# Reordering VectorE's additions, 40 gather columns and earlier register loads in a graph network on one core

## The edit

It does these things:

- VectorE's additions of a group's chunk sums (`add_chunk`) stand at the start of a slot and between the other operations of the slot; before, they stood together after them. In layer 1 they lie around the one-hot, the product with the relations and its reduction, in layer 2 around the four weighted one-hots.
- The gather ring of layers 1 and 2 has 40 columns, not 32. The memory comes from the edge tables of the first stage, which are moved into the arena that the ring shares. The ring places are computed by a division through a multiplication and a shift, and in another place (`keep_order`, before the permutation; it was `place_table`, after it).
- TensorE loads the four ring places of a group into registers ahead of its waits.
- The slots of the last two node tiles in layer 1 are two earlier (`T1`). `finish_order` for attention stands at slot 101 of layer 2, not 105. In attention the scores stand last in the slot, and a tile's end is one slot earlier (`T3`).
- The table of relations compares 16-bit numbers with 16-bit numbers.

```diff
@@ -83,20 +83,23 @@
 
 
     NCOL = -(-E // P)
-    RING = 32
+    RING = 40
     DUE = [-(-((k + 1) * E // TILES // P + k + 1) // 4) for k in range(TILES)]
     COLUMN = [min(NCOL - 1, j - max(k for k in range(TILES) if k * E // TILES // P + k <= j)) for j in range(CHUNKS)]
     assert NCOL - 1 + LAST < USED <= CHUNKS and NCOL > RING
 
+    INVERSE = (1 << 16) // RING + 1
+    assert all(c * INVERSE >> 16 == c // RING for c in range(CHUNKS))
     def landings(c, layer):
         return layer * len(range(c % RING, NCOL, RING)) + c // RING + 1
 
 
     DUE3 = [-(-((k + 1) * USED // LAST) // 4) for k in range(LAST)] + [-(-USED // 4)]
-    T1 = [d + 4 for d in DUE[:-2]] + [DUE[-1] + 2, DUE[-1] + 6]
+    T1 = [d + 4 for d in DUE]
     T2 = [d + 2 for d in DUE]
-    T3 = [d + 5 for d in DUE3]
+    T3 = [d + 4 for d in DUE3]
     assert all(b - a >= 4 for a, b in zip(T1, T1[1:])) and DUE[-1] <= GROUPS
...
@@ -202,36 +203,43 @@
         orders = []
         for name in ("dst", "src"):
             o = Order()
-            o.chunk = sb(f"{name}_chunk", [EP, CHUNKS], F32)
-            o.lane = sb(f"{name}_lane", [EP, CHUNKS], F16)
-            o.hi = sb(f"{name}_hi", [EP, CHUNKS], F32)
-            o.lo = sb(f"{name}_lo", [EP, CHUNKS], F16 if name == "dst" else F32)
 
             o.tid = sb(f"{name}_tid", [1, CHUNKS + TILES], I32)
             o.idx = sb(f"{name}_idx", [P, CHUNKS], I32)
             o.loc = sb(f"{name}_loc", [P, CHUNKS], F32)
             orders.append(o)
         by_dst, by_src = orders
...
+        place_of = sb("place_of", [1, CHUNKS], I32)
+        turns_of = lists[0:1, 4, :].bitcast(I32)
         loc16 = sb("loc16", [P, CHUNKS], F16)
-        et_f = sb("et_f", [P, CHUNKS], F32)
+        et16 = sb("et16", [P, CHUNKS], F16)
         weight = sb("weight", [P, CHUNKS], F32)
         slot_i = sb("slot_i", [P, CHUNKS], I32)
         slot2_i = sb("slot2_i", [P, CHUNKS], I32)
-        empty = weight
...
+        EDGES, SPACE, ROWS = 3 * CHUNKS + 8 * SCATTERED, 8 * CHUNKS + 3 * 8 * P, 16 * D
+        arena = sb("arena", [P, EDGES + SPACE + ROWS + YC * 512 + KH * R * D], F32)
+        by_dst.chunk, by_dst.hi = arena[:, 0:CHUNKS], arena[:, CHUNKS:2 * CHUNKS]
+        by_dst.lane = arena[:, 2 * CHUNKS:2 * CHUNKS + CHUNKS // 2].bitcast(F16)
+        by_dst.lo = arena[:, 2 * CHUNKS + CHUNKS // 2:3 * CHUNKS].bitcast(F16)
+        scatter_list = arena[:, 3 * CHUNKS:EDGES].bitcast(I32).rearrange("p (c a) -> p c a", a=2)
+        cols = arena[:, EDGES:EDGES + SPACE]
+        AT = EDGES + SPACE
+        row_part = arena[:, AT:AT + ROWS]
         rows = row_part.rearrange("p (s c) -> p s c", c=D)
-        ystage = arena[:, SPACE + ROWS:SPACE + ROWS + YC * 512].rearrange("p (n c) -> p n c", c=512)
-        w_sb = arena[:, SPACE + ROWS + YC * 512:].rearrange("p (k c) -> p k c", k=KH)
-        ring_rows = [arena[:, a:a + RING * D].rearrange("p (s c) -> p s c", c=D) for a in (SPACE + ROWS - RING * D, SPACE)]
+        ystage = arena[:, AT + ROWS:AT + ROWS + YC * 512].rearrange("p (n c) -> p n c", c=512)
+        w_sb = arena[:, AT + ROWS + YC * 512:].rearrange("p (k c) -> p k c", k=KH)
+        ring_rows = [arena[:, a:a + RING * D].rearrange("p (s c) -> p s c", c=D) for a in (AT + ROWS - RING * D, AT)]
+        assert AT + RING * D <= AT + ROWS + YC * 512 + KH * R * D
 
         row_of = row_part[:, 0:CHUNKS]
...
@@ -568,8 +576,7 @@
                     last = pe.transpose(ps[:, u * P:(u + 1) * P], hot16[:, g % 4, :, u], ident16[:, :])
                 last.then_inc(done, 1)
 
-            def sum_group(g, layer, added, done):
-                places = loaded(PE, place_of[0:1, 4 * g:4 * g + 4], RING - 1)
+            def sum_group(g, layer, places, added, done):
                 for h in range(2):
                     p = 2 * g + h
 
@@ -606,12 +613,12 @@
                     root_product(y_ps[2], k % 5)
 
             pe.wait_ge(w2_in, 16 * (KH * YC + 1))
-            pe.wait_ge(placed, 1)
             for s in range(T1[LAST] + 1 + YC):
                 g = s - 3
                 if 0 <= g < GROUPS:
+                    places = loaded(PE, place_of[0:1, 4 * g:4 * g + 4], RING - 1)
                     pe.wait_ge(hot_w, g + 1)
-                    sum_group(g, 0, added1, summed1)
+                    sum_group(g, 0, places, added1, summed1)
                 if s < GROUPS:
                     turn_hot(s, turn16[0], hot_ready, (hotT_done, s), turnT)
                 g = s - 1
@@ -651,8 +658,9 @@
             for s in range(T2[LAST] + 4):
                 g = s - 1
                 if 0 <= g < GROUPS:
+                    places = loaded(PE, place_of[0:1, 4 * g:4 * g + 4], RING - 1)
                     pe.wait_ge(hot2, g + 1)
-                    sum_group(g, 1, added2, summed2)
+                    sum_group(g, 1, places, added2, summed2)
                     if g < BLOCKS:
                         permute(g + DST_BLOCKS)
...
@@ -1001,20 +1009,18 @@
 
             def keep_order(n, o):
                 dve.wait_ge(tabled, n + 1)
+                link(dve.tensor_copy(o.tid[:, :], order_ps[0:1, 0:CHUNKS + TILES]))
                 if n == 0:
-                    link(dve.tensor_copy(ranked_ids[:, :], order_ps[0:1, 0:CHUNKS + TILES]))
-                    link(dve.tensor_scalar(o.tid[:, :], ranked_ids[:, :], 31, None, ALU.bitwise_and))
-                else:
-                    link(dve.tensor_copy(o.tid[:, :], order_ps[0:1, 0:CHUNKS + TILES]))
+                    link(dve.tensor_scalar(place_of[:, :], o.tid[:, 0:CHUNKS], 5, None, ALU.arith_shift_right))
+                    link(dve.tensor_scalar(o.tid[:, :], o.tid[:, :], 31, None, ALU.bitwise_and))
+                    link(dve.scalar_tensor_tensor(out=place_of[:, :], in0=place_of[:, :], scalar=-1.0,
+                                                  in1=iota16[0:1, 0:CHUNKS], op0=ALU.mult, op1=ALU.add))
+                    link(dve.tensor_scalar(turns_of[:, :], place_of[:, :], float(INVERSE), None, ALU.mult))
+                    link(dve.tensor_scalar(turns_of[:, :], turns_of[:, :], 16, None, ALU.arith_shift_right))
+                    link(dve.scalar_tensor_tensor(out=place_of[:, :], in0=turns_of[:, :], scalar=-float(RING),
+                                                  in1=place_of[:, :], op0=ALU.mult, op1=ALU.add))
                 dve.nop().then_inc(tid_done, 1)
-            def place_table():
-                link(dve.tensor_scalar(place_of[:, :], ranked_ids[:, 0:CHUNKS], 5, None, ALU.arith_shift_right))
-                link(dve.scalar_tensor_tensor(out=place_of[:, :], in0=place_of[:, :], scalar=-1.0,
-                                              in1=iota16[0:1, 0:CHUNKS], op0=ALU.mult, op1=ALU.add))
-                link(dve.tensor_scalar(place_of[:, :], place_of[:, :], RING - 1, None, ALU.bitwise_and))
-                dve.nop().then_inc(placed, 1)
 
             def scan(o, k):
                 return dve.tensor_tensor_scan(run[:, k % 2, :], o.member[:, k % o.members, :], zeros16[0:EP, :],
...
@@ -1174,12 +1179,11 @@
             dve.nop().then_inc(rcnt_done, 1)
 
             finish_order(by_dst, 0)
-            place_table()
 
             def relations(a, b):
                 shape = [P, b - a, R]
                 link(dve.tensor_tensor(relation[:, a:b, :], iota16[:, 0:R].unsqueeze(1).broadcast_to(shape),
-                                       et_f[:, a:b].unsqueeze(2).broadcast_to(shape), ALU.is_equal))
+                                       et16[:, a:b].unsqueeze(2).broadcast_to(shape), ALU.is_equal))
             relations(0, 32)
 
             dve.wait_ge(root_out, TILES)
@@ -1190,13 +1194,14 @@
                 to = target[:, node_tile(tile, width)]
                 dve.tensor_tensor(to, source, to, ALU.add).then_inc(added, 1)
 
-            def add_pairs(g, o, done, added, target):
-                ids = tile_ids(DVE, o, g)
-                for h in range(2):
-                    p = 2 * g + h
+            def add_chunk(g, u, ids, done, added, target):
+                if not 0 <= g < GROUPS:
+                    return
+                p, v = 2 * g + u // 2, u % 2
+                if v == 0:
                     dve.wait_ge(done, p + 1)
-                    for v in range(2):
-                        add_sum(4 * g + 2 * h + v, ids[2 * h + v], sum_ps[p % 3][:, v * D:(v + 1) * D], added, target, D)
+                add_sum(4 * g + u, ids[u], sum_ps[p % 3][:, v * D:(v + 1) * D], added, target, D)
 
             def hot_group(g):
                 dve_in = loc16[:, 4 * g:4 * g + 4].unsqueeze(1).broadcast_to([P, P, 4])
@@ -1233,26 +1238,33 @@
             assert 3 + TILES < COUNT_AT and PLACE_AT + 2 * TILES + 1 < GROUPS
 
             for s in range(T1[LAST] + 2 + YC):
+                g = s - 4
+                ids = tile_ids(DVE, by_dst, g) if 0 <= g < GROUPS else None
+                add_chunk(g, 0, ids, summed1, added1, acc)
                 if s < GROUPS:
                     at_least(dve, hot_w, s - 3)
```

(89 more changed lines are left out.)

## The program it belongs to

```python
def _rgcn_conv(x, W, Wroot, b, src, dst, etype):
    N = x.shape[0]
    R = W.shape[0]
    xs = x[src]
    seg = dst * R + etype
    sums = jax.ops.segment_sum(xs, seg, num_segments=N * R)
    cnt = jax.ops.segment_sum(jnp.ones_like(xs[:, 0]), seg, num_segments=N * R)
    mean = sums / jnp.maximum(cnt, 1.0)[:, None]
    mean = mean.reshape(N, R, -1)
    return x @ Wroot + b + jnp.einsum('nrd,rde->ne', mean, W)
...
    # graph attention, 4 heads of 64
    x = h @ W
    el = x @ Wl.T
    er = x @ Wr.T
    e = el[src] + er[dst]
    e = jnp.exp(jax.nn.leaky_relu(e, negative_slope=0.2))
    rowsum = jax.ops.segment_sum(e, src, num_segments=N)
    w = e / jnp.maximum(rowsum, EPS)[src]
    heads = [jax.ops.segment_sum(w[:, hd:hd + 1] * x[dst], src, num_segments=N) for hd in range(H)]
    out = jax.nn.elu(jnp.stack(heads, axis=1) + b)
...
h = jnp.maximum(_layernorm(x, axis=-1), 0.0)
h = jnp.maximum(_rgcn_conv(h, W1, Wroot1, b1, src, dst, etype), 0.0)
x = x + _rgcn_conv(h, W2, Wroot2, b2, src, dst, etype)
h = jnp.maximum(_layernorm(x, axis=-1), 0.0)
x = x + attention(h)
```

## Baseline

| | |
|---|---|
| time, median of 3 runs (lowest, highest) | 2014.87 us (2012.87, 2015.85) |
| the profiled execution's own time, its span | 2011.76 us, 2010.0 us |
| granted clock of TensorE, mean | 0.90 of full speed |
| busy: TensorE, VectorE, ScalarE, GpSimd | 1655.2, 1530.4, 840.8, 1344.6 us |
| first gather of layer 1 | 357.6 us |
| last products for layer 2's rows, last store | 927.10 us, 931.34 us |
| first gather of layer 2 in the chain of waits | 935.75 us |
| last gather of layer 2 issued, last sums of layer 2 begin | 1427.6 us, 1448.9 us |
| store of the last attention rows | 1461.59 us |
| last landing of attention rows in the chain of waits, last additions | 1986.99 us, 2000.2 us |

### One profiled run, no edit

The page is one execution under the profiler, slowest core; times in us unless marked ns, Lnnn a source line. Parts: engine busy times, 40 slices in busy tenths (PEclk is TensorE's granted clock), DMA queues, the critical chain, the costliest instruction groups (busy, mean ns, idle before and its releaser), DMA issues.

```text
span 2010.0 us, 31782 instructions
## 1 busy us (share of the span) xinstructions
PE 1655.2 (82%) x7457; PEld 1084.9 (54%) x7457; DVE 1530.4 (76%) x4830; ACT 840.8 (42%) x2285; POOL 1344.6 (67%) x1390
## 2 busy tenths in 40 slices
PE   7989997688878888887877778777678888888886
PEld 3456554455545555554455555555455666655664
DVE  8999866566577777654888888888847777777776
ACT  3422665244444444453555555555223223222322
POOL 0177775677767777733777777777367777777774
PEclk9989999699989999999998989999867786888777
DMA  6322112255545555532333333333111111111111
GB/s 214 130 71 94 64 51 91 80 145 157 154 123 149 152 149 149 139 108 87 105 107 106 107 107 107 105 106 108 50 25 34 36 34 34 36 34 34 37 34 26
DMA packets 102828, 185.02 MB, mean 92 GB/s; under 512 B 33698, under 2 KB 45324, under 8 KB 102652
## 3 DMA queue, kind: packets, MB, share of 16 engines
q0 software_dynamic: 56800, 117.38, 22.8%
q1 hardware_dynamic: 45852, 65.61, 9.2%
HBM read 126.08 MB, written 56.81 MB: 91 GB/s over the span
## 4 chain that ended last, share of the span: by engine, by line
DVE 22%; POOL 16%; issue 9%; PE 6%; DMA 3%; DVEq 3%; ACT 0%; POOLq 0%; SPq 0%; ACTq 0%
POOL arena L440 14%; DVE xb L1191 7%; DVE hot L1283 4%; DVE arena L1066 4%; DMA arena<-attention_rows,src_idx 3%; PE bank L581 3%; POOL arena L428 1%; DVEq L307 1%; DVE acc L1191 1%; PE bank L473 1%; DVEq L1191 1%; DVE arena L1063 1%; PE bank L684 1%; DVE arena L1335 1%; DMA arena<-y_rows,dst_idx 1%
## 5 line engine op out<-in xcount | busy, mean ns | idle before, releaser
L428 POOL DMA_INDIRECT arena<-y_rows,dst_idx x782 | 753.5, 963 | 332.8 <-issue 215.4
L581 PE MATMUL bank<-arena,hot 128*128 x1664 | 466.9, 411 | 206.0 <-DVE xb L1191 98.3
L440 POOL DMA_INDIRECT arena<-attention_rows,src_idx x416 | 397.5, 956 | 161.9 <-issue 119.5
L581 PEld LDWEIGHTS bank<-arena,hot 128*128 128x128 f32 x1664 | 303.5, 197 | 362.0 <-issue 329.8
L1191 DVE TENSOR_TENSOR acc<-bank,acc 128x256 f32 (+1 forms) x832 | 352.9, 424 | 87.1 <-issue 32.0
L684 PE MATMUL bank<-arena,hot 128*128 128x260 f32 x832 | 319.5, 521 | 80.9 <-DVE acc L1191 80.4
L473 PE MATMUL bank<-arena,hT 128*128 128x512 f32 x700 | 336.5, 610 | 1.4 <-ACT arena L739 0.9
L416 POOL DMA_INDIRECT slots<-scatter_list x184 | 191.0, 1038 | 144.9 <-DVE scatter_list L1053 86.5
L684 PEld LDWEIGHTS bank<-arena,hot 128*128 128x128 f32 x832 | 187.3, 251 | 172.1 <-issue 118.3
L709 ACT ACTIVATE arena<-arena,src_hi 128x128 f16<-128x128 f16 x392 | 146.0, 564 | 219.6 <-DVE arena L1063 219.6
L490 PE MATMUL turn<-arena 128*128 128x416 f16 x600 | 217.5, 363 | 4.3 <-ACT arena L709 4.3
(11 more groups left out here) (231 smaller groups left out, 2041.7 us busy)
## 6 DMA issues: line engine op xcount, KB each, us to landing
y_rows<-arena SPq DMA_DIRECT2D x200, 256.0 KB
arena<-y_rows,dst_idx POOLq DMA_INDIRECT x782, 2.8
arena<-attention_rows,src_idx POOLq DMA_INDIRECT x416, 2.4
arena<-in_L_gnn_W SPq DMA_DIRECT2D x16, 256.0 KB, 4.4
out<-arena SPq DMA_DIRECT2D x24, 128.0 KB
slots<-scatter_list POOLq DMA_INDIRECT x184
xb<-in_x SPq DMA_DIRECT2D x1, 1280.0 KB, 9.0
xb<-in_x SPq DMA_DIRECT2D x1, 1152.0 KB
```

What stands on the lines that cost most here:

```text
L428: pool.indirect_dma_start(out=ring_rows[layer][:, c % RING, :], out_offset=None, in_=y_dram[layer], in_offset=bass.IndirectOffsetOnAxis(ap ...
L440: pool.indirect_dma_start(out=arows[:, s, :], out_offset=None, in_=tab_dram, in_offset=bass.IndirectOffsetOnAxis(ap=by_src.idx[:, c:c + 1] ...
L581: last = pe.matmul(sum_ps[p % 3][:, v * D:(v + 1) * D], hot[:, ring_slot(g, 2 * h + v), :], ring_rows[layer][:, bass.ds(places[2 * h + v], ...
```

## Forecast, written ahead of the run

Three gather stages set the time: GpSimd's pace in layer 2 and attention, the loop of TensorE and VectorE in layer 1. 2014.87 - 40 - 10 - 1 + 2 gave about 1966 us; predicted 1967 us, between 1942 and 1994.

## Measured

Run time went down by 3.8%.

The changed kernel takes 1936.19 us (median, 1934.67 to 1937.69) where the kernel before took 2013.87 us beside it: 77.7 us less, ratio 0.9616 with a 95% interval of 0.9599 to 0.9632. The profiled execution has a span of 1935.9 us.

What follows compares the result with a forecast made beforehand.

Steps and rivals of the forecast that it cites:

- Layer 1, 40 us: Layer 1, held by the loop of TensorE and VectorE: earlier additions, more ring columns and earlier tile slots win 40 us.
- The 3 us for the two earlier tile slots: End of layer 1: the two earlier tile slots save about two products, 3 us.
- With the additions first in the slot, PSUM banks come free before VectorE's other work.: Layer 1: half to two thirds of TensorE's 77.1 us of waits for additions to acc were to go.
- Eight more ring columns to cover what stays.: Gather ring in layer 1: eight more columns cover the waits for additions that remain; no size of its own.
- Layer 2, 10 us: End of layer 2: less lag from last gather to last sums, and finish_order off the path; 10 us.
- The way to a slower end: VectorE stands at late sums, TensorE waits 0.3 us in each of 208 slots; about 2025 us, slower at chance 0.04.
- Attention and the first stage: Attention, paced by GpSimd, gains 1 us in its tail; the ring-place table costs the first stage about 2 us.
- The floor: Layer 1: 391 gathers at 1.25 us from 357.6 us end at 846 us, some 20 us tail; 60 us most to win.

## Looking back

### Why the prediction was wrong

The forecast was 1967 us with a range of 1942 to 1994 us, from four terms: 40 us out of layer 1, 10 us out of layer 2, 1 us out of attention, 2 us more in the first stage. The direction was right; the time, 1936.19 us, lies 6 us below the range. Of the 31 us by which the forecast was too long, 16.7 us lie ahead of layer 2, where 54.7 us were won and 38 us forecast, and 10.2 us in layer 2, where 20.2 us were won.

The main cause of the gain is VectorE's new order, in which the additions are set between other operations and early in the slot: that alone took the kernel before from 2013.95 to 1958.07 us, 55.9 of the 77.7 us. The second is that TensorE's register loads stand ahead of its waits: that alone gave 18.9 us. Put back one at a time, they cost 56 us (1992.57 us with the additions as before) and 20 us (1955.93 us with the loads as before).

**Layer 1, 40 us: the step that failed.** The forecast reckoned with the additions, the ring and the two earlier tile slots, and had no term for the register loads. The stage came to its last store 54.7 us earlier. The additions alone gave 42 us of that, so 40 us was right for the additions by themselves; the loads alone gave 20.1 us and cost 13.9 us when put back. Their idle time was in the profile but did not look like theirs: most of it stood with the waits for additions. With the loads moved and no addition touched, TensorE's waits for layer 1's additions fell from 77.1 to 50.1 us. The reading that fits is that TensorE and VectorE wait on each other in a circle, and that 0.6 us at the head of TensorE's slot delays the sums, the additions behind them, and the next sums. The 3 us for the two earlier tile slots were not tested by themselves.

**"With the additions first in the slot, PSUM banks come free before VectorE's other work."** This is a part of the mechanism, and in layer 1 the smaller one. With all four additions together at the start of the slot the kernel took 1973.98 us, with them together at its end 1992.57 us, and with them set between 1936.19 us. Layer 1's last store came 12.6 us earlier with the additions together at the start than at the end, and another 18.4 us earlier with them set between. Two additions in a row start about 0.6 us apart, since the second waits for the first and its address register is set after that. With a one-hot between them this time is used: two additions and two one-hots take 1.19 us, where four and four in rows took 3.12 us, or 1.56 us for half of them. The hint stood in the trace before: VectorE waited 22.5 us for its own additions in each of the two layers. In layer 2 the order's 19.1 us do not show this mechanism: with the additions together, 16.7 us of them lay in gathers that themselves took longer (busy 395.0 us, and 378.8 us in the changed kernel), for a reason that stays open. VectorE also loads a group's tile numbers into registers ahead of its additions, and 30.6 us of its idle time stood there in layer 1 before, put down to issue. That load moved with the additions, and no run moves it alone.

The Trainium skill, "VectorE: DVE Perf Modes", section "The DRAIN you can't avoid", gives eight copies in a row the same time with a semaphore after each as with one after the last, so that the semaphore costs nothing extra there. No run here takes the semaphore away from the additions. What stands between two of them here is another thing, a wait on the one before with an address register set behind it.

**"Eight more ring columns to cover what stays."** They covered nothing: with 32 columns layer 1's last store came at 876.1 us and with 40 at 876.6 us, and the time, 1940.11 us, cannot be told from 1936.19 us by their intervals. With the additions in their old place they gave nothing either: 1992.57 us with 40 columns and the rest of the change, 1992.6 us with 32 columns and the loads alone. GpSimd's waits for ring places, 45.4 us before, were passed on from the loop of TensorE and VectorE: with the rest of the change they fell to 31.4 us at 32 columns.

**Layer 2, 10 us.** The place was right, the end of the layer and not its gathers, and the size was half: 20.2 us. GpSimd kept its pace before too, with VectorE's loop behind it by a lag that the ring covered: from the last gather to the first of attention it took 36.4 us, and 12.6 us after. The additions alone shortened the layer by 14.2 us. `finish_order`, VectorE's closing step in sorting the edges for attention, stood in the chain of waits between the last addition and the last statistics, from 1451.39 to about 1456.1 us, some 5 us, and is out of that place after. That is read from the traces (with the additions moved alone it still stood there, from 1395.31 us on, and the stretch was 18.8 us long); no run moves it alone. Two runs narrow it: with the loads put back the layer was 0.8 us longer and with 32 columns no longer, so neither is the missing 6 us; and with the additions put back but `finish_order` moved the layer took 531.8 us, 0.9 us less than before, so the move pays only once VectorE is no longer late.

**The way to a slower end.** It was that VectorE stands at additions whose sums are late and holds up what lies behind them. It does stand there: 75.0 us in layer 1 and 56.9 us in layer 2, and 1.3 and 5.1 us before. No loss came of it: TensorE's waits for additions fell to 10.0 and 12.5 us, so VectorE now waits where it was late before.

**Attention and the first stage.** Attention takes 546.8 us, 546.0 us before; in six other variants it lies between 545.7 and 548.6 us, so nothing was won by its order. The ring-place table did not delay the first gather, which starts at 356.2 us and not at 357.6 us.

**The floor held.** 391 gathers at GpSimd's pace were put at 846 us, with some 20 us of tail behind them; the last gather of layer 1 starts at 856.3 us, and the last store 20.3 us later. The forecast named 60 us as the most to win, and 54.7 us were won.

### What to carry to other kernels

Where two engines wait on each other and their loop sets the pace, a fraction of a microsecond at the head of one engine's slot can cost the loop more than it shows, and the profile can book it as a wait for the other engine; so look for register loads and waits at the head of each slot before trusting the name of the releaser. In layer 1 here TensorE's loads cost 20.1 us with the old order and 13.9 us with the new one; in layer 2, where VectorE's own work filled the chain of waits, the same loads cost next to nothing (532.7 us with them behind the wait, 532.2 us ahead of it). Operations that each wait for the one before them belong between independent ones: here two additions and two one-hots took 1.19 us set between each other, and half of a row of four and four 1.56 us. A full ring is a sign of a slow consumer, and here more places helped neither the slow consumer nor the faster one.

### What the runs showed of the hardware

With TensorE's four register loads put back behind a wait, idle stretches of about 0.6 us (18.0 us in 31) stood at the head of its slots in layer 1; with the loads ahead of the wait none is shown there.

An indirect gather, whose median is 946 ns, took up to 1.65 us when the four additions stood together at the start of the slot. In that run's window from 1000 to 1300 us, 25 of 228 gathers took 1.3 us or more, and at 0.8 us from the start of each VectorE was in the four 16-bit one-hots of a slot that serve attention's order. All 25 ended 0.11 to 0.13 us behind the end of these one-hots. Some 30 other gathers met such one-hots at the same point and stayed short. In the same window of the kernel before no gather was that long, in the changed kernel one, and with the additions moved alone four. Why these one-hots hold up a gather in one order and seldom in the others is open, since no run moved them. The Trainium skill, "SBUF — State Buffer", section "SBUF: two separate sides", has VectorE in some of its faster modes lock a port pair that it shares with GpSimd, so that descriptors of GpSimd's transfers wait. Gathers that end just behind the one-hots, as the one from 1208.41 to 1210.01 us behind one-hots that ended at 1209.89 us, would agree with that, and no run here proves it.
